# A graph network on one core: an order of stages for each engine in each edge pass, and a second bank for the dense sums of three layers

### What does this kernel compute?

```python
# block 0: attention over edges, gate, layer norm, leaky slope
a = einsum('ehd,ehd->eh', q[src], k[dst]) / sqrt(D);  sa = segment_softmax(a, dst)
agg = segment_sum(v[src] * sa, dst)
g = sigmoid(concat([skip, agg, skip - agg]) @ Wg + bg);  rst = g * skip + (1 - g) * agg
# block 1: max pooling
pooled = relu((x[src] * edge_weight) @ pool_w.T + pool_b);  agg = max(segment_max(pooled, dst), 0)
out = relu(concat([x, agg]) @ final_w.T + final_b)
# block 2: messages and a GRU cell
messages = segment_sum(h[src] @ W_msg.T + b_msg + edge_embed[edge_type], dst)
h_new = gru_cell(messages, h)
# block 3, twice: attention with a loop on each node
e = exp(leaky_relu(a_src[src] + a_dst[dst]) - m[dst]);  alpha = e / segment_sum(e, dst)
x = layernorm(x + segment_sum(h[src] * alpha, dst) + bias) * gamma + beta
# after each block
x = layernorm(x + block(x))
```

### What was edited?

The three fixed orders become tables: for each engine, and for each edge pass that is first in a tick's list, one order of the stages. A number is the edge stage k. Ticks without an entry keep the order of before; of the numbered stages those of one k now run together, where a group of k ran before. On VectorE the tails are split into the dense tail and the edge tail. In layers L1, L30 and L31 the dense sums of odd units go to another bank (3 or 2) in place of 4; the last three of L1 stay with bank 4.

```diff
+ORDER = {
+    "PE": {
+        "a0": "sum first turn_v 2 turn 0 1".split(),
+        "b0": "sum 5 first 1 2 3 turn_v turn 0".split(),
+        "e1": "sum 4 first 2 3 turn_v turn 0 1".split(),
+        "e2": "turn sum 3 5 1 4 2 first turn_v 0".split(),
+        "a3.0": "sum first turn_v turn 1 0".split(),
+        "b3.0": "sum turn_v turn 4 0 first 1".split(),
+        "a3.1": "sum first turn_v turn 0 1".split(),
+        "b3.1": "sum 4 first 2 3 turn_v turn 0 1".split(),
...
+        "": "sum 4 5 6 7 8 first 2 3 turn_v turn 0 1".split(),
+    },
+    "ACT": {
+        "a0": "early mix sum first tails 2 turn_v norm turn 0 1".split(),
+        "b0": "early mix sum 5 first tails 2 turn_v 0 3 norm turn 1".split(),
+        "e1": "early mix sum 4 first tails 2 3 turn_v norm turn 0 1".split(),
+        "e2": "early mix sum 4 turn 5 2 first tails turn_v norm 0 1 3".split(),
+        "a3.0": "early mix sum first tails turn_v norm turn 0 1".split(),
+        "b3.0": "early sum mix 4 turn_v first tails norm turn 0 1".split(),
+        "a3.1": "early mix sum first tails turn_v norm turn 0 1".split(),
+        "b3.1": "early mix sum turn_v 4 first tails 2 3 norm turn 0 1".split(),
...
+        "": "early mix sum 4 5 6 7 8 first tails 2 3 turn_v norm turn 0 1".split(),
+    },
+    "DVE": {
+        "a0": "early mix sum fold first tail turn_v edge_tail 2 norm edge_fold 0 1".split(),
+        "b0": "mix sum early 5 first fold tail 2 turn_v norm edge_fold 0 1 3 edge_tail".split(),
+        "e1": "early mix sum fold 4 first tail edge_tail 2 3 turn_v norm edge_fold 0 1".split(),
+        "e2": "early 0 mix sum fold 4 2 5 tail 1 3 turn_v norm first edge_fold edge_tail".split(),
+        "a3.0": "early mix sum fold first tail edge_tail 1 turn_v norm edge_fold 0".split(),
+        "b3.0": "early mix turn_v sum 0 fold 4 first tail edge_tail norm edge_fold 1".split(),
+        "a3.1": "early mix sum fold first tail edge_tail turn_v norm edge_fold 0 1".split(),
+        "b3.1": "early 4 mix sum 0 fold first tail edge_tail 3 turn_v norm edge_fold 2 1".split(),
...
+        "": "early mix sum fold 4 5 6 7 8 first tail edge_tail 2 3 turn_v norm edge_fold 0 1".split(),
+    },
+}
...
+        def sum_bank(gd):
+
+            layer, i = divmod(gd, ND)
+            if layer == L1 and i >= ND - 3:
+                return 4
+            return {L1: 3, L30: 2, L31: 2}.get(layer, 4) if gd % 2 else 4
+
+        def order_of(t, engine):
+
+            first = plan[t]["edge"][0][0] if plan[t]["edge"] else ""
+            return ORDER[engine].get(first, ORDER[engine][""])
...
-                bank = bank_for(4, d["out"].at(gd))
+                bank = bank_for(sum_bank(gd), d["out"].at(gd))
...
             for t in range(NT):
-                early_norms(t)
-                if t - 2 in started and started[t - 2] // ND == L2:
-                    dense_turn_v(started[t - 2])
-                if t - 3 in started:
-                    dense_sum(started[t - 3])
-                if t - 2 in started:
-                    dense_fold(started[t - 2])
-                edge_steps(t, (4, 5, 6, 7, 8))
-                if t - 1 in started:
-                    dense_first(started[t - 1])
-                tails(t)
-                edge_steps(t, (2, 3))
-                if t - 2 in started and started[t - 2] // ND != L2:
-                    dense_turn_v(started[t - 2])
-                if t - 1 in started:
-                    dense_norm(started[t - 1])
-                edge_fold(t)
-                edge_steps(t, (0, 1))
-
+                for stage in order_of(t, "DVE"):
+                    if stage == "early":
+                        early_norms(t)
+                    elif stage == "mix":
+                        if t - 2 in started and started[t - 2] // ND == L2:
+                            dense_turn_v(started[t - 2])
+                    elif stage == "sum":
+                        if t - 3 in started:
+                            dense_sum(started[t - 3])
+                    elif stage == "fold":
+                        if t - 2 in started:
+                            dense_fold(started[t - 2])
+                    elif stage == "first":
+                        if t - 1 in started:
+                            dense_first(started[t - 1])
+                    elif stage == "tail":
+                        dense_tail(t)
+                    elif stage == "edge_tail":
+                        edge_tails(t)
+                    elif stage == "turn_v":
+                        if t - 2 in started and started[t - 2] // ND != L2:
+                            dense_turn_v(started[t - 2])
+                    elif stage == "norm":
+                        if t - 1 in started:
+                            dense_norm(started[t - 1])
+                    elif stage == "edge_fold":
+                        edge_fold(t)
+                    else:
+                        edge_steps(t, stage)
```

More of the change, by code:

```diff
@@ L110, in make_plan @@
     return ticks, started
+ORDER = {
[8 more added lines that the diff above has]
+        "b3.1": "sum 4 first 2 3 turn_v turn 0 1".split(),
+        "s3.0": "sum 4 5 6 7 8 first 2 3 turn_v turn 0 1".split(),
+        "s0": "sum 4 5 6 7 8 first 2 3 turn_v turn 0 1".split(),
+        "s3.1": "sum 4 5 6 7 8 first 2 3 turn_v turn 0 1".split(),
+        "": "sum 4 5 6 7 8 first 2 3 turn_v turn 0 1".split(),
[9 more added lines that the diff above has]
+        "b3.1": "early mix sum turn_v 4 first tails 2 3 norm turn 0 1".split(),
+        "s3.0": "early mix sum 4 5 6 7 8 first tails 2 3 turn_v norm turn 0 1".split(),
+        "s0": "early mix sum 4 5 6 7 8 first tails 2 3 turn_v norm turn 0 1".split(),
+        "s3.1": "early mix sum 4 5 6 7 8 first tails 2 3 turn_v norm turn 0 1".split(),
+        "": "early mix sum 4 5 6 7 8 first tails 2 3 turn_v norm turn 0 1".split(),
[9 more added lines that the diff above has]
+        "b3.1": "early 4 mix sum 0 fold first tail edge_tail 3 turn_v norm edge_fold 2 1".split(),
+        "s3.0": "early mix sum fold 4 5 6 7 8 first tail edge_tail 2 3 turn_v norm edge_fold 0 1".split(),
+        "s0": "early mix sum fold 4 5 6 7 8 first tail edge_tail 2 3 turn_v norm edge_fold 0 1".split(),
+        "s3.1": "early mix sum fold 4 5 6 7 8 first tail edge_tail 2 3 turn_v norm edge_fold 0 1".split(),
+        "": "early mix sum fold 4 5 6 7 8 first tail edge_tail 2 3 turn_v norm edge_fold 0 1".split(),
+    },
+}
@@ L1023, in soft_3, with edge_steps @@
                     last.then_inc(q["returned"].sem, 1)
-            def edge_steps(t, ks):
-                for name, u, k in steps_at(t, ks):
+            def edge_steps(t, stage):
+                for name, u, k in steps_at(t, (int(stage),)):
                     if name == "a0":
@@ L1044, in _ @@
             for t in range(NT):
-                if t - 3 in started:
-                    dense_sum(started[t - 3])
-                edge_steps(t, (4, 5, 6, 7, 8))
-                if t - 1 in started:
-                    dense_first(started[t - 1])
-                edge_steps(t, (2, 3))
-                if t - 2 in started:
-                    dense_turn_v(started[t - 2])
-                if t in started:
-                    dense_turn(started[t])
-                edge_steps(t, (0, 1))
+                for stage in order_of(t, "PE"):
+                    if stage == "sum":
+                        if t - 3 in started:
[6 more added lines that the diff above has]
+                            dense_turn_v(started[t - 2])
+                    elif stage == "turn":
+                        if t in started:
+                            dense_turn(started[t])
+                    else:
+                        edge_steps(t, stage)
         @block.scalar
@@ L1188, in dense_sum @@
                     act.wait_ge(*d_stored.at(gd - 3))
-                sc.activation(flat(xo[gd % 3]), banks[4], ACT.Square, scale=INV_ROOT).then_inc(d["sq"].sem, 1)
+                sc.activation(flat(xo[gd % 3]), banks[sum_bank(gd)], ACT.Square, scale=INV_ROOT).then_inc(d["sq"].sem, 1)
             def copy_turned(a, which, u, bank, to, freed):
@@ L1349, in _ @@
             for t in range(NT):
-                early_norms(t)
-                if t - 2 in started and started[t - 2] // ND == L2:
-                    dense_turn_v(started[t - 2])
-                if t - 3 in started:
-                    dense_sum(started[t - 3])
-                edge_steps(t, (4, 5, 6, 7, 8))
-                if t - 1 in started:
-                    dense_first(started[t - 1])
-                if not tanh_at(t):
-                    tails(t)
-                edge_steps(t, (2, 3))
-                if t - 2 in started and started[t - 2] // ND != L2:
-                    dense_turn_v(started[t - 2])
-                if t - 1 in started:
-                    dense_norm(started[t - 1])
-                if t in started:
-                    dense_turn(started[t])
-                edge_steps(t, (0, 1))
```

(27 more changed lines are left out.)

### What did one profiled run look like?

One profiled execution on the slowest core, in us unless ns is written; L12 is line 12 of the kernel. 1 busy time (PEld: TensorE's weight loads), 2 busy tenths in 40 slices (PEclk: granted clock), 3 DMA queues, 4 the chain that ended last, 5 costly groups with the idle time before them and its releaser, 6 DMA issues.

```text
span 4565.3 us, 65317 instructions
## 1 busy us (share of the span) xinstructions
PE 3582.6 (78%) x21452; PEld 2745.5 (60%) x21452; DVE 2898.1 (63%) x5211; ACT 2122.1 (46%) x4915; POOL 2103.2 (46%) x2218
## 2 busy tenths in 40 slices
PE   5999975777777798888888887777766667997776
PEld 4888875666666555554444444457645555885665
DVE  5556556566666677776566665555556665776776
ACT  2555544455555575555444433344333333663443
POOL 5666677775000436664444455447500002770555
PEclk9999998899999999999999999988778888998999
DMA  3444453233333454443333344446544444883332
GB/s 102 136 138 136 139 91 67 67 107 102 98 101 107 147 178 133 138 136 111 105 104 104 102 129 131 133 152 210 174 122 125 125 129 147 247 247 108 109 119 93
DMA packets 598038, 587.50 MB, mean 129 GB/s; under 512 B 70851, under 2 KB 431955, under 8 KB 597668
## 3 DMA queue, kind: packets, MB, share of 16 engines
q1 hardware_dynamic: 541260, 496.96, 36.3%
q0 software_dynamic: 56448, 86.36, 7.8%
HBM read 381.07 MB, written 206.27 MB: 129 GB/s over the span
## 4 chain that ended last, share of the span: by engine, by line
PE 49%; DVE 21%; issue 10%; ACT 10%; POOL 8%; SPq 1%; DMA 1%; DVEq 0%; another core or an unknown queue 0%; ACTq 0%; POOLq 0%
PE psum L655 27%; POOL kept L542 4%; PE psum L639 4%; PE psum L643 4%; DVE agg L1605 3%; DVE xo L1531 3%; DVE dsm L1511 2%; PE psum L710 2%; POOL dsm L559 1%; DVE esm L1511 1%; POOL esm L565 1%; PE psum L711 1%; PE psum L752 1%; PE psum L708 1%; DVE mid L1649 1%
## 5 line engine op out<-in xcount | busy, mean ns | idle before, releaser
L542 POOL DMA_INDIRECT kept<-table,row_at x784 | 807.7, 1030 | 1214.1 <-DMA table<-eo 992.4
L643 PE MATMUL psum<-split,ones_bf 128*128 128x512 bf16 x637 | 257.2, 404 | 504.8 <-issue 136.0
L1511 DVE TENSOR_REDUCE dsm<-xo 128x4 f32<-128x512 f32 x490 | 333.2, 680 | 390.6 <-ACT xo L1189 390.4
L1189 ACT ACTIVATE xo<-psum 128x512 f32<-128x512 f32 x490 | 292.0, 596 | 595.9 <-PE psum L655 495.0
L1531 DVE TENSOR_TENSOR xo<-psum,dsm 128x512 f32<-128x512 f32 x490 | 337.0, 688 | 168.4 <-ACT dsm L1134 94.8
L643 PEld LDWEIGHTS psum<-split,ones_bf 128*128 128x128 bf16 x637 | 63.3, 99 | 580.9 <-issue 413.5
L655 PE MATMUL psum<-wt,xT 128*128 128x128 f32 x2352 | 397.4, 297 | 0.0
L655 PEld LDWEIGHTS psum<-wt,xT 128*128 128x128 f32 x2352 | 371.8, 212 | 17.4 <-issue 3.6
L639 PE MATMUL psum<-ident,xr 128*128 128x128 f32 x1960 | 311.3, 284 | 26.1 <-DVE embed_s L1507 13.5
L639 PEld LDWEIGHTS psum<-ident,xr 128*128 128x128 f32 x1960 | 247.7, 147 | 113.8 <-issue 83.5
L619 POOL DMA_INDIRECT out_x<-kept,end_at x196 | 199.6, 1018 | 247.4 <-DVE kept L1536 199.3
(11 more groups left out here) (334 smaller groups left out, 9363.4 us busy)
## 6 DMA issues: line engine op xcount, KB each, us to landing
table<-xo SPq DMA_DIRECT2D x392, 256.0 KB
xr<-table SPq DMA_DIRECT2D x392, 256.0 KB
exd<-table SPq DMA_DIRECT2D x294, 256.0 KB, 4.3
table<-eo SPq DMA_DIRECT2D x196, 256.0 KB
x<-table SPq DMA_DIRECT2D x147, 256.0 KB, 2.9
mask<-same_row SPq DMA_DIRECT2D x245, 128.0 KB, 4.5
xr<-in_x SPq DMA_DIRECT2D x98, 256.0 KB
out_x<-xo SPq DMA_DIRECT2D x98, 256.0 KB
```

The source lines that it names most:

```text
L542: gp.indirect_dma_start(out=kept[:, G * u + j, :], out_offset=None, in_=table, in_offset=bass.IndirectOffsetOnAxis(ap=rows_at[:, G * u + j ...
L643: te.matmul(rows4(bank), ones_bf[:, 0:P], split[:, i, 0:P].unsqueeze(1).broadcast_to([P, G, P]), start=True, stop=True)
L1189: sc.activation(flat(xo[gd % 3]), banks[4], ACT.Square, scale=INV_ROOT).then_inc(d["sq"].sem, 1)
L1511: ve.tensor_reduce(to, squares, AX, ALU.add).then_inc(signal.sem, 1)
```

### How fast was the old version?

| | |
|---|---|
| median of 3 runs | 4558.39 us (4557.0 to 4567.14) |
| the profiled execution's own time | 4567.06 us |
| its span | 4565.3 us |
| TensorE matmul (PE) busy | 3582.6 us, 78% |
| VectorE (DVE) busy | 2898.1 us, 63% |
| ScalarE (ACT) busy | 2122.1 us, 46% |
| GpSimd (POOL) busy | 2103.2 us, 46% |
| mean DMA rate | 129 GB/s |
| mean granted clock of TensorE | 0.94 of full |

### Did it help?

Run time went down by 7.5%.

The kernel after takes 4217.97 us (median, 4214.49 to 4221.22) against 4557.69 us of the kernel before in the same comparison: ratio 0.925, 95% interval 0.9234 to 0.9266, 340 us less. Instructions (65317) and moved bytes (587.50 MB) are the same; the time gone is waiting, and matmuls that ran at the low clock.

A forecast was written before the change was run, and what follows sets the result against it. TensorE is busiest (78% of the span), but the prediction took waits from stage order in the in-order queues as what costs time in edge passes. Savings 89 + 60 + 46 + 28 + 44 = 267 us give about 4291 us, range 4190 to 4430.

The forecast's parts named there:

- The weighting in b3.0: Pass b3.0, VectorE: weighting the next unit fits into the wait for the edge tile's square; 89 us less.
- The weighting in b3.1: Pass b3.1: the weighting also moves ahead of a tail; a third of 132 us of idle TensorE, 44 us less.
- Pass b0: Pass b0: turn of weighted rows moves ahead, edge tail behind the scan; a quarter of 184 us idle TensorE, 46 us.
- Pass e2: Pass e2: the new stage order saves a quarter of TensorE's 113 us of idle time, 28 us.
- The bank: Layers with the spare bank: about half of TensorE's waits for the dense tail lie there; 60 us less.
- The way to the other side: Edge passes b0, e2, b3.0: a stage moved ahead blocks its queue for a late signal; about 4700 us, slower 0.08.

### Why the prediction held, and which terms were mis-sized

The forecast was 4291 us, 267 less; the kernel takes 4218, 340 less and within the range of 4190 to 4430. The mechanism was the forecast one, work moved into waits. Measured in the finished kernel every term was larger than forecast, so no error cancelled another; but three of the five (for passes b0, e2 and b3.1) were a quarter or a third of TensorE's idle time, shares that no row gave, and that they were of the right order is luck.

**The main cause.** In pass b3.0 VectorE's scan (the running sum over a unit's edges) releases a sum on TensorE, that a square on ScalarE, and that a reduction on VectorE. VectorE works its queue in order, and it reached its long edge work (the weighting of the next unit's rows, 1.8 us), and behind it the next scan, only after it had sat out the wait for that square. The change puts the weighting into the wait. With that single move, in pass b3.0 alone, the kernel took 4454.7 us, 107 less. In b3.1, where no dense units run and the weighting's place is all that differs on VectorE, the pass went from 346.5 to 279.8 us with VectorE's order alone, 67 less. Together that is half of the 340 us. VectorE's table alone, with the other engines' orders and the bank as before, gave 254 us. The Trainium skill, "PSUM — Partial Sum Buffer", section "Engine vs sequencer instructions", has VectorE's and ScalarE's queues as strict FIFO; these runs agree, since the same instructions in another order on VectorE gave 254 us.

**The weighting in b3.0, predicted at 89 us (1.82 us in each of 49 units).** The mechanism was right, the size too small: 110 us of the pass with this move alone. VectorE's wait for the square fell with it from 155.9 to 25.5 us. The step left out what idleness does to TensorE. In one unit of the kernel before it stood still for 5.4 us and then ran the stage that the scan had released at a granted clock of 0.50; from that stage's first large matmul to ScalarE's square it was 3.66 us, against 1.94 us in the unit before, where the clock was 1.00. Over the pass this time was 2.78 us in the mean, with 25 of 47 units slow, and 2.26 us with the weighting moved, with 9 of 46 slow: 25 us in 48 steps, enough for the missing 21. This is measured on the loop; that the low clock alone makes the difference is argued, as no run held the clock fixed. The Trainium skill, "TensorE: Matmul & The Clock Gate", section "What's actually happening", gives TensorE two clocks, 1.2 GHz when idle and 2.4 GHz when busy; the rows agree, with 0.50 and 1.00 of full in stretches of one kind.

**The weighting in b3.1, predicted at 44 us (a third of TensorE's idle time).** 67 us, by VectorE's order alone. The step sized the gain by a share of idle time, where VectorE's own waits say more: 58.3 us for the square ahead of its second reduction and 27.0 us for the scale of the edge tail (the write of the finished rows), 85.3 in all. With the weighting moved ahead of both, 22.7 us of waits are left. With the weighting put between the edge tail and that reduction, so that the wait for the scale came back (27.1 us), the pass took 298 us, 18 more than in the kernel after.

**Pass b0, predicted at 46 us (a quarter of its idle TensorE).** 70 us; 56 of them by VectorE's order. One reason given, that VectorE's edge tail moves behind the scan, holds: with the tail put back ahead of the scan, 24 us return. The prediction missed the other half, an operation of 0.7 us (stage 3 of the edge), which also moved behind the scan: with it put back, 24.5 us return. The other reason given, the earlier turn of weighted rows on TensorE, is one of the moves in TensorE's and ScalarE's orders, which gave 14 together; no run tried it alone.

**Pass e2, predicted at 28 us (a quarter of its idle TensorE).** 47 us, 32 of them by VectorE's order. With the first dense stage put back ahead of the dense tail on VectorE, 22 us return; with the edge tail put back right behind the dense tail, 11 us return, hardly more than passes of unchanged code differ (up to 9 us). Which waits these moves filled stays open.

**The bank, predicted at 60 us.** 31 us alone and 66 on top of the new orders. The step started from TensorE's waits for the dense tail, 229.8 us, gave about half of them to the layers with the bank and took about half of that. The bank alone ended 149 us of these waits, two thirds, and a fifth of that became time. In b3.0 the bank alone ended 29 us of waits and moved the pass not at all (485.6 against 484.6 us), because the dense sum's next input came no earlier; with the new orders it is worth 29 us there. In a3.0 TensorE's 33.9 us of waits for the tail are gone and the pass kept its length, 234 against 235 us. GpSimd sets it: in the kernel after it spends 173.8 of 235 us in the stretch of a3.0 on gathers, and nothing but issue stands between one and the next:

```profile
2913.00:3148.00 235.00, 184.74 (x1205) 173.37 (x1204) 132.06 (x242) 97.57 (x240) 173.83 (x182) 0.79 0.70 208
```

```profile
POOL kept L601 <- issue: 55.5, 182, 0.3
```

173.8 + 55.5 is 229 of 235 us. TensorE, freed from one wait, waits 40.7 us for loaded rows instead, for which it had waited 0.5 us. That GpSimd is the limit is read from these lines; no run had fewer gathers.

**The way to the other side (a stage moved ahead blocks its queue, 4700 us).** It did not set the result, but it exists: in b3.0 TensorE's and ScalarE's new orders, added to VectorE's without the bank, made the pass 15 us longer (389 against 374), and VectorE's and ScalarE's new orders with TensorE's old one, bank included, took 401. With all the new orders and the bank, but the weighting back behind the wait, the pass took 503 us, 18 more than before the change. The gains of b3.0 do not add: moving the weighting is worth 110 us by itself and 143 with the rest in place.

### What carries over to other kernels?

When several in-order engines pass one unit around, look on each engine for the wait inside the loop and ask which longer, already possible work stands behind it in that queue; move that work ahead of the wait. Here VectorE's order alone gave 254 of 340 us, though TensorE was the busiest engine. In pass b3.0 the gain was the hidden work plus what TensorE had lost to the low clock after its idle stretches. A wait's sum is not what its removal gives: in b3.0 a second buffer gave nothing while another input of the same instruction came just as late, and 29 us once the orders had changed, so try it again after such a change.

### What did the runs show of the hardware?

Two things stand out. The low clock after an idle stretch lengthens the loop that caused the idleness: in pass b3.0, with the same instructions, TensorE's busy time was 328 us at a mean granted clock of 0.87 (the kernel before), 292 at 0.95 (after) and 357 at 0.82 (weighting put back, the rest new). And a chain of gathers from GpSimd kept one rhythm through all eight kernels: pass a3.0, four gathers for each of 49 units, took 231.2 to 235.8 us whatever the other engines did. In the kernel after, GpSimd's gathers of that pass start 1.25 us after one another, 0.94 us busy and 0.30 us of issue.
